# A decoder layer on eight cores: a reordered opening, and GpSimd's and VectorE's operations in another order

## The diff under test

Opening: the first weight tile is handled in halves (gate, then up), each with its own semaphores, through VectorE, GpSimd, ScalarE and TensorE. x is loaded tile by tile. The queue's order becomes weight tile 0, x tile 0, weight tile 1, x tile 1, weight tiles 2 and 3; the rest (context, x tiles 2 and 3, the key and value halves of wkv, wq in four pieces) is issued inside the loop of loads. VectorE starts the first rounding pass before the maxima of tiles 1 and 2. Order of work: GpSimd adds a tile of the dilated attention to x one step later in its list, behind the scaling of another weight tile; ScalarE takes magnitudes ahead of the second layer norm's moments; in the third stage VectorE normalises and rounds x between the exponents of a chunk and its inverse scales.

```diff
@@ SyncE
-                for j in range(2):
-                    load_gate_up(sp, j)
+                load_gate_up(sp, 0)
                 load_x(sp, 0)
+                load_gate_up(sp, 1)
+                load_x(sp, 1)
                 for j in range(2, RAW):
                     load_gate_up(sp, j)
-                sp.dma_start(ctx_in[:], ctx_t).then_inc(S["ctx_loaded"], 16)
-                sp.dma_start(wkv_sb[:], wkv_t).then_inc(S["wkv_loaded"], 16)
-                load_x(sp, 1)
-                sp.dma_start(wq_sb[:], wq_t.rearrange("(c p) n -> p c n", p=P)).then_inc(S["wq_loaded"], 16)
                 for j in range(STEPS - RAW):
                     sp.wait_ge(S["wy_ready"], j + 1)
                     load_gate_up(sp, j + RAW)
+                    if j == 0:
+                        sp.dma_start(ctx_in[:], ctx_t).then_inc(S["ctx_loaded"], 16)
+                        load_x(sp, 2)
+                    if j == 1:
+                        sp.dma_start(wkv_sb[:, D:2 * D], wkv_t[:, D:2 * D]).then_inc(S["wv_loaded"], 16)
                     if j >= 2:
                         turn_gate_up(sp, j - 2)
+                    if j == 2:
+                        load_x(sp, 3)
+                    if j == 3:
+                        sp.dma_start(wkv_sb[:, 0:D], wkv_t[:, 0:D]).then_inc(S["wk_loaded"], 16)
+                    if 4 <= j < 4 + C:
+                        sp.dma_start(wq_sb[:, j - 4, :],
+                                     wq_t[(j - 4) * P:(j - 3) * P, :]).then_inc(S["wq_loaded"], 16)
@@ GpSimd
-                    if part == 0 and 1 <= t <= T:
+                    if part == 1 and 1 <= t <= T:
                         until_freed(pool, ("out1", t - 1))
                         pool.tensor_tensor(x_in[:, t - 1, :], tmp1[:, (t - 1) % 2, :], x_in[:, t - 1, :],
                                            ALU.add).then_inc(S["x1_ready"], 1)
-                    if part == 1 and 1 <= t <= T:
                         power(pool, 2, t - 1)
-                scaled_rows(0)
+                for m, ready, done in ((0, "first_r_half_ready", "first_y_half_ready"), (1, "wr_ready", "wy_ready")):
+                    pool.wait_ge(S[ready], 1)
+                    pool.tensor_tensor(in_blocks(w_y[:, 0, m, :]), in_blocks(w_raw[:, 0, m, :]),
+                                       spread(w_r[:, 0, m * DB:(m + 1) * DB], DB), ALU.mult).then_inc(S[done], 1)
+                power(pool, 1, 0)
                 scaled_rows(1)
-                power(pool, 1, 0)
@@ VectorE, opening
-                for j in range(2):
-                    inverse(j, powers(j, block_maxima(j)))
+                for m in range(2):
...
+                    done = count(dve.tensor_reduce(w_top[:, 0, blocks], in_blocks(w_raw[:, 0, m, :]), AX_X, ALU.max,
+                                                   apply_absolute_value=True))
...
                 for j in range(STEPS):
-                    if j == 0:
-                        top_done = block_maxima(2)
...
                     sum_done = count(dve.scalar_tensor_tensor(out=total, in0=magnitude, scalar=W_FLOOR, in1=total,
                                                               op0=ALU.max, op1=ALU.add))
-                    if later:
+                    if j == 0:
+                        inverse(1, powers(1, block_maxima(1)))
+                    elif later:
                         pow_done = powers(j + 2, top_done)
...
+                    if j == 0:
+                        top_done = block_maxima(2)
...
+                    if j == 0:
+                        pow_done = powers(2, top_done)
@@ VectorE, third stage
                     if i < CHUNKS:
-                        gated(i)
+                        powers_done = gated(i)
+                    if i in QUANTISE_AT:
+                        normalised = normalise_x(QUANTISE_AT[i])
+                    if i - 1 in QUANTISE_AT:
+                        round_x(QUANTISE_AT[i - 1])
+                    if i < CHUNKS:
+                        inverses(i % RING, i % RING, powers_done, "scales_ready")
...
                     if i in QUANTISE_AT:
-                        quantise_x(QUANTISE_AT[i])
-                    if i - 1 in QUANTISE_AT:
-                        round_x(QUANTISE_AT[i - 1])
+                        scales_x(QUANTISE_AT[i], normalised)
@@ ScalarE
-                magnitudes(0)
+                for m, ready, done in ((0, "first_y_half_ready", "first_abs_half_ready"), (1, "wy_ready", "wabs_ready")):
+                    act.wait_ge(S[ready], 1)
+                    act.activation(w_abs[:, 0, m, :], w_y[:, 0, m, :], ACT.Abs, scale=W_STEP).then_inc(S[done], 1)
                 spread_powers(0)
+                normalise_act(act, xn1[:, 0, :], 1, 0)
                 for j in range(STEPS):
                     t, part = divmod(j, PARTS)
+                    if j + 1 < STEPS:
+                        magnitudes(j + 1)
                     if part == 0 and 2 <= t < T + 2:
                         act.wait_ge(S["x1_ready"], t - 1)
                         moments_act(act, x_in[:, t - 2, :], 2, t - 2, t - 1)
                     if j + 1 < STEPS:
-                        magnitudes(j + 1)
                         spread_powers(j + 1)
-                    if j == 0:
-                        normalise_act(act, xn1[:, 0, :], 1, 0)
```

More of the change, by code:

```diff
@@ L302, in decoder_layer @@
         signals = (
-            "eps_set", "sum2_ready", "sum3_ready", "squares2_ready", "squares3_ready", "less_mean3_ready", "shift3_ready",
+            "first_gate_loaded", "first_r_half_ready", "first_y_half_ready", "first_abs_half_ready", "eps_set", "sum2_ready", "sum3_ready", "squares2_ready", "squares3_ready", "less_mean3_ready", "shift3_ready",
             "x_f_ready",
             "pool_chain", "dve_chain",
-            "ctx_loaded", "wq_loaded", "wkv_loaded", "wo_loaded", "stored", "last_stored",
+            "ctx_loaded", "wq_loaded", "wv_loaded", "wk_loaded", "wo_loaded", "stored", "last_stored",
             "var1_ready", "var2_ready", "var3_ready", "rstd1_ready", "rstd2_ready", "rstd3_ready",
@@ L315, in decoder_layer @@
         S = {name: sem(name) for name in signals}
-        x_loaded = [sem(f"x_loaded{a}") for a in range(2)]
+        x_loaded = [sem(f"x_loaded{t}") for t in range(T)]
         w_loaded = [sem(f"w_loaded{a}") for a in range(RAW)]
@@ L326, in load_gate_up @@
         def load_gate_up(eng, j):
-            eng.dma_start(w_raw[:, j % RAW, 0, :], wg_dram[j]).then_inc(w_loaded[j % RAW], 16)
+            eng.dma_start(w_raw[:, j % RAW, 0, :], wg_dram[j]).then_inc(
+                S["first_gate_loaded"] if j == 0 else w_loaded[j % RAW], 16)
             eng.dma_start(w_raw[:, j % RAW, 1, :], wu_dram[j]).then_inc(w_loaded[j % RAW], 16)
@@ L332, in load_down, with load_x @@
                           wd_dram[k]).then_inc(d_loaded[k % D_RAW], 16)
-        def load_x(eng, a):
+        def load_x(eng, t):
             for e in range(2):
-                eng.dma_start(x_in[e * HALF:(e + 1) * HALF, 2 * a:2 * a + 2, :],
-                              x_dram[e, :, 2 * a:2 * a + 2, :]).then_inc(x_loaded[a], 16)
+                eng.dma_start(x_in[e * HALF:(e + 1) * HALF, t, :], x_dram[e, :, t, :]).then_inc(x_loaded[t], 16)
         def flat(ap):
@@ L472, in project_k @@
             pe.wait_ge(S["ctx_loaded"], 16)
-            pe.wait_ge(S["wkv_loaded"], 16)
+            pe.wait_ge(S["wk_loaded"], 16)
             fill_done(pe.matmul(where(("k", oc))[:, 0, :], wkv_sb[:, cols], ctx_in[:], start=True, stop=True), ("k", oc))
@@ L479, in project_q @@
                 until_free(pe, ("q", oc))
-                pe.wait_ge(S["wq_loaded"], 16)
+                pe.wait_ge(S["wq_loaded"], 16 * C)
             until_freed(pe, ("xT2", T // 2 * (a + 1) - 1))
@@ L661, in block_maxima @@
                 def block_maxima(j):
-                    dve.wait_ge(w_loaded[j % RAW], 32 * (j // RAW + 1))
+                    dve.wait_ge(w_loaded[j % RAW], 32 * (j // RAW + 1) - (16 if j % RAW == 0 else 0))
                     return count(dve.tensor_reduce(w_top[:, j % SCALES], in_blocks(flat(w_raw[:, j % RAW])), AX_X,
@@ L701, in attend @@
                     if part == 0 and t + 1 < T:
-                        dve.wait_ge(x_loaded[(t + 1) // 2], 32)
+                        dve.wait_ge(x_loaded[t + 1], 32)
                         moments_of(dve, link, x_in[:, t + 1, :], 1, t + 1)
@@ L788, in clip, with powers_of, inverses, normalise_x @@
                     return dve.tensor_scalar(dst, src, ACT_MAX, -ACT_MAX, ALU.min, ALU.max, saturate=False)
-                def scales_of(src, r, p, signal):
+                def powers_of(src, r, p):
                     link(dve.tensor_reduce(top[:, r, :], in_blocks(src), AX_X, ALU.max, apply_absolute_value=True))
-                    link(dve.tensor_scalar(power2[:, p, :].bitcast(I32), top[:, r, :].bitcast(I32), EXPONENT, None,
-                                           ALU.bitwise_and))
```

(43 more changed lines are left out.)

## What the kernel has to compute

```python
x = x + dilated_attention(layernorm(x))                 # segments of 128 rows, 16 heads, every second row
x = x + cross_attention(layernorm(x), ctx, Wq, Wkv, Wout)   # causal, 16 heads of 32, 512 x 512
x = x + ffn(layernorm(x), w_gate, w_up, w_down)

def _quantize_mx(x, ebits, mfrac, emax_elem, max_norm):  # blocks of 32 along the last axis
    amax = jnp.max(jnp.abs(xb), axis=-1, keepdims=True)
    sexp = jnp.floor(jnp.log2(amax)) - emax_elem
    scale = jnp.exp2(sexp)
    return _quantize_elem(xb / scale, ebits, mfrac, max_norm) * scale
...
gate = q_act(x) @ q_w(w_gate).T; up = q_act(x) @ q_w(w_up).T
inter = silu(gate) * up
out = q_act(inter) @ q_w(w_down).T
```

## Baseline

| | |
|---|---|
| time, median of 3 runs | 264.03 us (263.39 to 264.72) |
| the profiled execution's own time | 262.25 us |
| its span on the slowest core | 260.0 us |
| VectorE busy | 214.6 us (83%) |
| TensorE busy | 207.4 us (80%) |
| ScalarE busy | 153.6 us (59%) |
| GpSimd busy | 138.2 us (53%) |

### Profiler output for the unedited kernel

How to read it: one execution, slowest core, us unless ns; L and a number is a source line. 1 busy time by engine, 2 the same in 40 slices (tenths; PEclk the granted TensorE clock), 3 DMA queues, 4 the chain that set the end, 5 groups by cost and what they waited for, 6 DMA issues and landing times.

```text
span 260.0 us, 4739 instructions; the slowest of 8 cores (256.9 to 260.0 us)
## 1 busy us (share of the span) xinstructions
PE 207.4 (80%) x1592; PEld 116.2 (45%) x1592; DVE 214.6 (83%) x419; ACT 153.6 (59%) x371; POOL 138.2 (53%) x137
## 2 busy tenths in 40 slices
PE   0156685894988889898898898999989889698963
PEld 0034544462455673554554644465434344244431
DVE  3596999999969998598998967768757999999671
ACT  1357269797388563877897886787632234243330
POOL 4633328356355332245556555485652788887740
PEclk9999999998559999999999999999999999999989
DMA  6999966464929522983333232202110000101003
GB/s 135 298 227 338 174 122 128 118 168 81 217 73 225 90 40 43 119 225 83 82 81 82 66 99 64 61 20 24 21 22 20 0 0 4 40 0 40 3 0 81
DMA packets 41239, 24.16 MB, mean 93 GB/s; under 512 B 26624, under 2 KB 34816, under 8 KB 41216
## 3 DMA queue, kind: packets, MB, share of 16 engines
q1 hardware_dynamic: 41136, 23.73, 41.6%
q10 hardware_dynamic: 80, 0.13, 0.1%
HBM read 16.52 MB, written 1.05 MB: 68 GB/s over the span
## 4 chain that ended last, share of the span: by engine, by line
DVE 38%; PE 24%; issue 11%; POOL 9%; ACT 7%; DMA 6%; SPq 3%; POOLq 1%; DVEq 0%; ACTq 0%
DMA w_raw<-in_w_up_dram 6%; DVE nmx L743 4%; PE psum L1243 4%; PE psum L1303 4%; DVE top L792 3%; DVE w_grid L875 3%; PE psum L1261 3%; POOL w_y L557 3%; DVE w_y L866 3%; DVE d_y L726 3%; POOL iq L601 2%; DVE inter L819 2%; DVE w_top L663 2%; PE psum L1231 2%; POOL inter L601 2%
## 5 line engine op out<-in xcount | busy, mean ns | idle before, releaser
L557 POOL TENSOR_TENSOR w_y<-w_raw,w_r 128x1024 f32<-128x1024 f32 x16 | 30.6, 1911 | 26.1 <-DVE w_r L673 26.1
L1028 ACT ACTIVATE p<-psum,nmx 128x512 f32<-128x512 f32 (+3 forms) x64 | 33.4, 534 | 13.1 <-DVE nmx L743 13.1
L743 DVE TENSOR_REDUCE nmx<-psum 128x2 f32<-128x1024 f32 (+3 forms) x32 | 26.1, 817 | 14.3 <-PE psum L1247 14.3
L1325 PE MATMUL psum<-w_gu,xq_t 128*128 128x512 bf16 x128 | 30.1, 379 | 0.8 <-ACT xq_t L1069 0.8
L1224 PE MATMUL psum<-w_abs,ident_b 128*128 128x512 bf16 x32 | 13.4, 511 | 21.7 <-ACT w_abs L963 21.7
L963 ACT ACTIVATE w_abs<-w_y 128x1024 bf16<-128x1024 f32 x16 | 16.8, 1049 | 21.3 <-POOL w_y L557 21.3
L585 POOL TENSOR_SCALAR d_grid<-d_grid 128x512 bf16<-128x512 bf16 x16 | 9.8, 613 | 35.4 <-DVE d_grid L734 35.4
L1243 PE MATMUL psum<-k_sb,q_sb 32*128 32x512 f32 (+3 forms) x128 | 25.9, 480 | 0.3 <-DVE w_grid L875 0.3
L663 DVE TENSOR_REDUCE w_top<-w_raw 128x32 f32<-128x1024 f32 x16 | 19.4, 1214 | 7.6 <-DMA w_raw<-in_w_up_dram 7.5
L1261 PE MATMUL psum<-ident,p 128*128 128x128 f32 x160 | 23.3, 276 | 2.7 <-DVE pt L755 2.4
L1077 ACT ACTIVATE silu<-psum 128x512 f32<-128x512 f32 x16 | 9.6, 597 | 23.0 <-PE psum L1325 23.0
(11 more groups left out here) (108 smaller groups left out, 498.0 us busy)
## 6 DMA issues: line engine op xcount, KB each, us to landing
w_raw<-in_w_gate_dram SPq DMA_DIRECT2D x16, 256.0 KB, 4.3
w_raw<-in_w_up_dram SPq DMA_DIRECT2D x16, 256.0 KB, 4.8
d_raw<-in_w_down_dram SPq DMA_DIRECT2D x16, 256.0 KB, 3.1
x_in<-in_x_dram SPq DMA_DIRECT2D x4, 256.0 KB, 8.9
wq_sb<-in_wq_t_dram SPq DMA_DIRECT2D x1, 1024.0 KB, 14.9
wo_sb<-in_wo_t_dram SPq DMA_DIRECT2D x1, 1024.0 KB, 6.7
out_dram<-x_res SPq DMA_DIRECT2D x7, 128.0 KB, 2.3
wkv_sb<-in_wkv_t_dram SPq DMA_DIRECT2D x1, 512.0 KB, 11.2
```

The lines of the kernel that those rows point to most:

```text
L557: pool.tensor_tensor(in_blocks(flat(w_y[:, j % 2])), in_blocks(flat(w_raw[:, j % RAW])), spread(w_r[:, j % SCALES], NB), ALU.mult).then_in ...
L743: dve.tensor_reduce(nmx2[:, u, 2 * pr:2 * pr + 2], where(label)[:, :, 0:(qt + 1) * P], AX_X, ALU.max, negate=True).then_inc(S["nmx_ready"], 1)
L1028: ins = act.activation(p2[:, (4 * u + hh) % P2_RING, 0:m], where(label)[:, hh % 2, 0:m], ACT.Exp, bias=nmx2[:, u, hh:hh + 1], accum_out=su ...
L1325: last = pe.matmul(where(label)[:, j, :], xq_t[:, t % 2, c * P:(c + 1) * P], w_gu[:, j, c, m * CH:(m + 1) * CH], start=(c == 0), stop=(c = ...
```

## Timing with the edit

Change in run time: -2.9%.

The changed kernel takes 0.9713 of the time before (95% interval 0.9654 to 0.9773), 7.6 us less at 263.71 us: about 256.1 us. This compares undisturbed runs; the plain median of all four timed runs, 261.18 us, contains two in which the cores of one die ran slower.

A forecast was written before the change was run, and what follows sets the result against it. VectorE was taken to bound the first stage. Savings 2.8 + 2.3 + 0.7 + 1.0 + 0.3 = 7.1 us, less about 1 us for extra instructions and competing loads, gave 6 us: 258.0 us, between 254.5 and 261.5 us.

The forecast's parts named there:

- VectorE bounds the first stage: First stage: VectorE is busy 29.48 of 30 us from 25 to 55 us, so time no longer lost in the opening reaches the end.
- The opening: Start of first stage: new queue, halves and earlier first pass remove waits of 2.81, 2.31 and about 0.7 us.
- The transfers ahead of tile 4: Load queue in the opening: tile 4 then stands behind 2.5 MB instead of about 4.3 MB, so its 2.31 us wait goes.
- The addition to x, moved behind the next scaling: First stage, GpSimd's list: the move takes away about 1 us of the 2.5 us VectorE waits for magnitudes.
- The third stage: Third stage, VectorE at 26.61 and GpSimd at 24.58 of 30 us: only the operations' order moves, saving 0.3 us.
- The strongest way to end slower: First stage: 2.25 MB moved among the transposes make a later weight tile some 2 us late at three or four steps.
- The later addition delays the second norm: Other part of the slower case: later addition to x delays second norm and projections; with the late loads, about 266 us.

## Looking back

### Why the prediction held in its total and missed in its parts

The forecast was 258.0 us (254.5 to 261.5), a gain of 6 us; the measured gain is 7.6 us, about 256.1 us. The main cause of the outcome is the pair of reordered lists in the middle of the first stage, GpSimd's addition to x behind the next scaling and ScalarE's magnitudes ahead of the moments: put alone into the old kernel they bring it to 0.9819 of its time, about 4.8 us of the 7.6, and with both put back the changed kernel stands at 0.9883.

*VectorE bounds the first stage, so what it doesn't lose there reaches the end.* Right on the usual core: the second stage takes 100.2 us before and after (median of the eight cores), whenever it starts.

*The opening: 2.81 us of waiting for tile 1, 2.31 us for tile 4 and 0.7 us for the first tile, 5.8 us in all.* This is the step that failed, by its size: step 2, counted from VectorE's first rounding pass in it, starts only 2.6 us earlier (24.77 to 22.18 us, medians of the cores). These waits did go, but two of them were read on core 2, where each was the largest of the eight: before tile 1 the cores waited 0.9 to 2.8 us (median 1.8) and before tile 4 0 to 2.3 us (median 0.8). Core 2 itself gained 3.5 us up to step 2. On core 1 VectorE's waits for loads in the opening fall by 4.0 us (6.5 to 2.5), but step 2 starts only 2.5 us earlier: a wait for magnitudes of 0.7 us came, and the halves add instructions (three more on VectorE; one, on core 2, was held by GpSimd for 0.61 us in place of 0.17). On core 2 the wait for x tile 0, which VectorE wants next, grew from 0.40 to 1.82 us: waits that stand one behind the other were counted as if each were removed alone. The halves and the earlier first pass do not bring the gain by themselves: with the queue's old order put back into the changed kernel step 2 starts at 24.41 us and the kernel takes 0.9805. The new queue without the halves was not run. The transfers ahead of tile 4 were undercounted, 4.75 MB before the change by the sizes of the loads, not 4.3; the sum used neither figure.

*The addition to x, moved behind the next scaling, saves about 1 us of the 2.5 us that VectorE waits for magnitudes.* Too small by a factor of four, counting both reordered lists, and not by this mechanism: the stretch between VectorE's first rounding passes of steps 2 and 15 shrinks by 4.43 us. On core 1 the sum closes: 4.27 us are 2.47 us of waits for magnitudes, all gone, three clips at 0.95 us back to 0.43 us (1.56 us), and 0.2 us of a wait for a transpose. The clips, VectorE's third pass over a weight tile, were in no wait list: a held operation shows as a longer one, with no idle time ahead of it. GpSimd's move gave VectorE these clips back and none of the wait for magnitudes: with ScalarE's old order put back that wait is 3.05 us (median of the cores), against 2.18 us before. It went, to 0.14 us, only when ScalarE's list was changed with GpSimd's, and for ScalarE's list the forecast had no term. In the changed kernel with ScalarE's old order steps 2 to 15 take 70.3 us, with GpSimd's 75.4 us, with both 72.7 us, with neither 67.3 us.

*The third stage: 0.3 us.* It gave 1.17 us (50.00 to 48.83 us), in every run that kept the new order, and nothing in the run that left it out. The normalising of x at chunk 3 took 1.27 us while GpSimd scaled a chunk, and takes 0.53 us now that it stands ahead of the scales which start GpSimd; rounding x fell from 1.27 to 0.42 us likewise. Over the stage these two gave back 4.1 us on core 1, counted from the start of each operation to the next, and 3.2 us were lost again: some inverse scales now come while GpSimd works, and take 0.97 us in place of 0.17.

```profile
202.90 1.04 POOL L612 TENSOR_TENSOR iq<-q,power 128x512 bf16<-128x512 fp8e4 x1
203.00 0.97 DVE L809 TENSOR_SCALAR rscale<-power 128x16 int32<-128x16 int32 x1
```

*The strongest way to end slower: loads among the transposes come late.* Didn't happen: with DMA at 0.93 of its time from 25 to 55 us no wait of VectorE for a weight tile shows there on the profiled core. *The later addition delays the second norm*: no; it starts 0.08 us after its input on core 1.

The gain does not need a better clock of TensorE, though the clock did move. From 60 to 70 us core 1 was granted a mean of 0.60 of the full clock before and 0.60 after, so mostly the lower of the two levels (1.2 GHz), and the values' product took 2.08 us in both, while step 9 to 10 fell from 7.6 to 5.66 us. Core 1 is the exception: the other seven were granted 0.57 to 0.84 there before and 0.83 to 0.90 after. With the new orders step 9 to 10 takes 5.66 or 5.67 us on every core, at a clock of 0.50 (core 1) or 0.86 (core 0). With the old ones it took 7.6 us on four cores that spent it at 0.50, and 6.39 us on core 3 at 0.73, so a low clock made that loss larger. It still costs elsewhere: on cores 0 and 4 of the changed kernel, at the lower level until 50.6 us, seven products on TensorE took 3.15 us in place of 1.67, and step 6 to 7 took 6.32 us in place of 4.83. Why the clock is higher with the new orders is not shown.

So errors of about -3 us in the opening and +4 us in the rest made a total inside the range: that it came so near is luck. Which cores lose how much to dips of the clock stays open: the spans of the changed kernel's cores run from 249.7 to 254.0 us.

### What to carry to other kernels

Look for operations of one form whose times differ within a trace (0.43 and 0.95 us): the excess is a wait that no wait list shows, and what GpSimd runs at that moment can be moved. Then look for the operation that is held in its place: here the inverse scales took back 3.2 us of 4.1. When an engine's list is reordered, follow the chain through every engine that passes the buffer on, and change their orders together: here one of the two orders without the other cost 3 to 8 us of a stretch. Removed waits add up only if the engine finds its next input ready; name that input before counting the second wait, and read each wait on all cores, as the slowest one showed the longest waits here.

### What the runs showed of the hardware

Most of VectorE's `tensor_scalar` operations ended a fixed time, set by their form, after a GpSimd operation that was running when they came: 0.28 us for the 128x1024 bf16 clip behind scalings, 0.27 us behind the extra addition, 0.28 us for the 128x512 float32 normalising of x, and 0.03 us for the 128x32 exponents behind a scaling (41.14 to 42.51 us against 42.48 us, core 1, with GpSimd's order put back into the changed kernel). Two such cases in the third stage before, on core 1:

```profile
209.10 1.15 POOL L601 TENSOR_TENSOR inter<-inter,rscale 128x512 f32<-128x512 f32 x1 [0.32 <-DVE rscale L795]
209.26 1.27 DVE L804 TENSOR_SCALAR x_f<-x_res,moments,rstd 128x512 f32<-128x512 f32 x1
...
213.49 1.15 POOL L601 TENSOR_TENSOR inter<-inter,rscale 128x512 f32<-128x512 f32 x1 [0.68 <-DVE rscale L795]
213.66 1.27 DVE L788 TENSOR_SCALAR q<-x_f 128x512 fp8e4<-128x512 f32 x1
```

The first ends at 210.53 us, 0.28 us after GpSimd's 210.25. The maxima (`tensor_reduce`, 1.21 us) keep their length beside a scaling. Two small forms were not held: the variance of one column kept its 0.15 us beside scalings, and the 128x32 inverse scales 0.17 to 0.20 us beside GpSimd's `rstd` of one column.

`scalar_tensor_tensor` was held where both its inputs lie in SBUF, and not where one is in PSUM. The first rounding pass of a w_down tile, 0.68 us alone, ended 0.54 to 0.55 us after GpSimd's operation; the same pass of a gate and up tile, which reads PSUM, kept its 1.22 us. One such case in the changed kernel, on core 1:

```profile
107.27 1.05 POOL L602 TENSOR_TENSOR d_q<-d_grid,d_pow 128x512 bf16<-128x512 bf16 x1
107.79 1.07 DVE L737 SCALAR_TENSOR_TENSOR d_y<-d_abs,d_y 128x512 f32<-128x512 bf16 x1
108.27 1.50 POOL L459 TENSOR_TENSOR d_y<-d_raw,d_r 128x512 f32<-128x512 f32 x1
```

VectorE's pass ends at 108.86 us, 0.54 us after GpSimd's 108.32, and GpSimd's next operation behind it takes 1.50 us in place of 1.05.

The Trainium skill, SBUF — State Buffer, section "Who interferes with whom", says that VectorE and GpSimd hold a shared pair of ports exclusively, whichever comes first, that `tensor_scalar` can take it, and that on trn2 `tensor_reduce` never does; the trace agrees with all three, but for the two small forms above. It was shown in the other direction too: GpSimd's `rstd` of one column, 0.55 us elsewhere, took 1.04 us at 62.75 us on core 1 before, beside VectorE's product of two bf16 tiles in SBUF, which the same section counts among the operations that contend with GpSimd's reads.
